# Norm statistics taken in the stage before, the bias outside the norm, a three-step refinement, gathers signalled per two tiles and the result stored in four pieces

## The chip, the core and the metric

The kernel runs on one core of one Trainium2 chip. The metric is the device time of one execution in microseconds (us), as the median of the runs shown. Durations inside the kernel come from one profiled execution.

## What is computed

Four layers, each of an attention block and a feed-forward block, both with a residual and a layer norm ahead, on a state x of 2 x 512 tokens with 256 columns. All of it is float32. In the names of the kernel:

- L0: attention of 16 heads of 64 over 2 x 1024 context tokens; then a mixture of 8 experts, of which each token uses its best two (`L0f`, gated by a sigmoid).
- L1: attention with one head of 256 and a mask; then a dense feed-forward with ternary weights and gelu (`L1f`), with output bias b2.
- L2: attention of 16 heads of 16 with an additive mask; then 8 experts, one for each token (`L2f`, relu).
- L3: attention of 16 heads of 64 without biases; then a shared expert and the best two of 8 experts (`L3s`, `L3f`, silu).

The norm subtracts the mean over the 256 columns and divides by the root of the variance plus 1e-5. After each attention of L0, L1 and L2 an output bias bo is added to the state as well.

## The kernel before, in words

The state `x` lies in SBUF as 8 tiles of 128 tokens by 256 columns. The program is a row of blocks; each block ends in a barrier of all engines, so a block is as long as its slowest engine. There are eight norm blocks, n0 to n7, one ahead of each attention (n0, n2, n4, n6) and of each feed-forward (n1, n3, n5, n7).

`layer_norm` is one such block. VectorE (DVE) runs `bn_stats` on each of 8 tiles, `bn_aggr` on each, adds epsilon (`ve`), waits for the square root `sd` of ScalarE (ACT), and makes one Newton step on 1/sd: reciprocal, square, times `ve`, then -0.5 and 1.5, then times r0. `link` counts each step into a semaphore on which VectorE itself waits. Then it writes the eight normalised tiles `xn`; TensorE (PE) turns them, two column blocks `k` by two halves, into four banks of PSUM; ScalarE copies the first half of each column block to `xnT` and VectorE the second. Between `xn` and these copies VectorE adds the bias to all of `x` (line 305), in the norms that have one: n0, n2, n3, n4.

What else sits in a norm block: in n1 and n5 the projections of keys or values for the last attention (`kv.project` on PE ahead of the transposes, `kv.take` on ACT on both sides of the square root); in n3 ACT first sums the magnitudes of the ternary weights; in n2 the DMA queue of SyncE (SP) issues the loads of the L1 attention, of its masks, and of the L1f weights, and then clears semaphores.

After a norm with an attention, the attention block starts. In L0 and L3 (`att.parted`) x and the weights are first split into two parts; in L1 TensorE waits for `q_zeroed`, which VectorE's memset of `sums` counts (line 1023); in L2 (`att.twice`) VectorE first makes `low_row`. The block ends with two additions of output projections to x, O0 and O1 (line 1108, two tiles each): with O0 open, tiles 0 to 3 are final, and after O0 tiles 4 and 5 are.

`routed_experts` ends so: GpSimd (POOL) gathers the expert outputs by token with 8 indirect DMAs for each choice c; VectorE waits for four of them at once (semaphores `gathered[c][half]`) and adds four tiles to x. The kernel's last block stores x, 1 MB, with one DMA.

```python
for j in range(TT):
    if j % 4 == 0:
        dve.wait_ge(gathered[c][j // 4], gathered_before[c] + 16 * TT // 2)
```

Of the kernel before, what the change touches and what calls it, by code (L numbers as in the profile page):

```python
# [17 lines left out]
F32 = mybir.dt.float32  # L18
# [5 lines left out]
ALU = mybir.AluOpType  # L24
# [3 lines left out]
P = 128  # L28
# [103 lines left out]
def build(nc, a, out):  # L132
    ctx = ExitStack()
    with ctx:
# [45 lines left out]
        token_no = sb("token_no", [P, TT])  # L180
        below = sb("below", [P, P])
# [61 lines left out]
        norms = {"calls": 0, "chain": 0, "bo": 0}  # L243
        ln_chain = sem("ln_chain")
        ln_bo_loaded = sem("ln_bo_loaded")
        ln_var_ready = sem("ln_var_ready")
# [5 lines left out]
        def layer_norm(name, bo=None, early=None, beside=None, kv=None):  # L252
# [5 lines left out]
            norms["calls"] += 1  # L258
            with ExitStack() as own:
                stats = sb(name + "_stats", [P, TT, 6], F32, own)  # L260
# [6 lines left out]
                bo_all = sb(name + "_bo", [P, D], F32, own)  # L267
                with nc.Block() as block:
# [10 lines left out]
                    def _(dve):  # L279
# [62 lines left out]


# [37 lines left out]
        def attention(att, norm, bo=None, first=False, early=None, ctx_parts=None, kv=None, split=None):  # L381
# [7 lines left out]
            with own:  # L389
# [77 lines left out]
                layer_norm(norm, bo=bo, early=first_of_all)  # L467
# [543 lines left out]
                def _(dve):  # L1011
                    if att.twice:
# [517 lines left out]


        def feed_forward(name, tiles, hid, gated, func, up, down, bias=False, beside=None, making=None,
                         routing=None):

# [842 lines left out]
```

## Time and profile before

| | |
|---|---|
| median of 3 runs | 2334.26 us (2333.29 to 2335.37) |
| the profiled execution's own time | 2335.36 us |
| its span in the trace | 2333.6 us |
| PE busy | 2066.2 us, 89% of the span |
| DVE busy | 1247.5 us, 53% |
| ACT busy | 975.7 us, 42% |
| POOL busy | 322.6 us, 14% |
| mean granted TensorE clock | 0.944 |

The span is what the trace covers; the execution's own time has 1.8 us more around it. Busy shares are means over stages with different limits.

### The profile page before, as it was taken

To read this page: it belongs to the slowest core of one execution; us is meant where nothing else is said; L and a number is where in the kernel's file an instruction comes from. 1 tells how busy PE (TensorE), PEld (TensorE's weight loads), DVE (VectorE), ACT (ScalarE), POOL (GpSimd) and SP (SyncE) were. 2 spreads that over 40 slices of the span, in tenths; PEclk is the share of its full clock that TensorE was granted. 3 is DMA by queue.
4 is the path that set the end of the run, shared out by engine and by line. 5 is a ranking of instruction groups with operands and counts; after the bars stand their busy time and mean duration, and the time that the engine had idled before them with its cause. 6 is when DMAs were issued, how large, how long until landed. Compare 5 with 4: busy or idle time off the path is not lost. (4 is left out here: it accounts for less than half of the span.)

```text
span 2333.6 us, 41028 instructions
## 1 busy us (share of the span) xinstructions
PE 2066.2 (89%) x14282; PEld 1574.9 (67%) x14283; DVE 1247.5 (53%) x2342; ACT 975.7 (42%) x1778; POOL 322.6 (14%) x360
## 2 busy tenths in 40 slices
PE   5999999999799696689999968759999999889994
PEld 3777777776688465556666646646767776779994
DVE  5555565555322465577777763145666766631111
ACT  3555445544332223356565642235565665211110
POOL 1111111111200200001110001021222221020002
PEclk9999999999999898889999988879999999899997
DMA  2400000002712710100000006331111110242311
GB/s 71 135 11 10 10 10 10 2 10 110 259 57 92 260 61 3 49 9 2 11 2 8 3 31 200 108 128 56 43 52 40 49 49 14 97 172 78 118 63 61
DMA packets 92721, 149.16 MB, mean 64 GB/s; under 512 B 11562, under 2 KB 68786, under 8 KB 88370
## 3 DMA queue, kind: packets, MB, share of 16 engines
q1 hardware_dynamic: 64984, 116.59, 14.9%
q10 hardware_dynamic: 23808, 20.98, 2.6%
q0 software_dynamic: 3840, 10.49, 1.4%
q8 instruction: 45, 0.74, 0.1%
q14 instruction: 44, 0.36, 0.1%
HBM read 103.33 MB, written 44.70 MB: 63 GB/s over the span
## 5 line engine op out<-in xcount | busy, mean ns | idle before, releaser
L763 PE MATMUL psum<-ident,L_prob 128*128 128x128 f32 x3136 | 426.1, 279 | 43.5 <-ACT L_probT L980 35.9
L763 PEld LDWEIGHTS psum<-ident,L_prob 128*128 128x128 f32 x3136 | 353.3, 142 | 156.3 <-ACT L_prob L914 76.3
L1040 DVE TENSOR_REDUCE L_negmax<-psum 128x1 f32<-128x1024 f32 x256 | 301.6, 1220 | 257.5 <-PE psum L718 257.5
L914 ACT ACTIVATE L_prob<-psum,L_negmax 128x1024 f32<-128x1024 f32 x256 | 283.6, 1112 | 285.3 <-DVE L_negmax L1040 285.3
L733 PE MATMUL psum<-L_probT,L_V 128*64 128x256 f32 (+2 forms) x3200 | 349.4, 389 | 5.1 <-ACT L_probT L980 5.1
L718 PE MATMUL psum<-L_K,L_Q 64*128 64x512 f32 (+1 forms) x2048 | 296.6, 418 | 15.1 <-ACT L_prob L914 7.8
L1188 DVE COPY L_probT<-psum 128x512 f32<-128x512 f32 x392 | 252.5, 685 | 74.7 <-PE psum L763 68.4
L733 PEld LDWEIGHTS psum<-L_probT,L_V 128*64 128x64 f32 (+2 forms) x3200 | 188.3, 131 | 137.1 <-issue 67.6
L980 ACT COPY L_probT<-psum 128x512 f32<-128x512 f32 x392 | 210.5, 585 | 138.3 <-PE psum L763 136.5
L718 PEld LDWEIGHTS psum<-L_K,L_Q 64*128 64x128 f32 (+1 forms) x2048 | 182.2, 188 | 78.3 <-issue 35.0
L914 ACT ACTIVATE L_prob<-L_prob,L_negmax 128x1024 f32<-128x1024 f32 x128 | 147.6, 1153 | 157.7 <-DVE L_negmax L1060 157.6
L1056 DVE CUSTOM_DVE_ANT_0 L_prob<-psum,L_mbias 128x1024 f32<-128x1024 f32 x128 | 156.7, 1224 | 42.3 <-PE psum L718 33.7
L1247 POOL TENSOR_TENSOR L_K<-L_k_raw,L_K 128x512 fp32r<-128x512 f32 x80 | 103.7, 1296 | 400.3 <-ACT L_K L906 400.1
L1877 PE MATMUL psum<-L3f_sortedT,L3f_up_sb 128*118 x1280 | 146.7, 277 | 7.6 <-issue 7.6
L1877 PEld LDWEIGHTS psum<-L3f_sortedT,L3f_up_sb 128*118 128x118 f32 x1280 | 146.0, 186 | 9.3 <-issue 8.2
L1229 POOL COPY L_rexp<-L_recip 128x256 f32<-128x256 f32 x84 | 34.3, 409 | 531.1 <-DVE L_recip L1117 522.2
L1912 ACT ACTIVATE L3f_gate<-psum 118x512 f32<-118x512 f32 x40 | 23.9, 597 | 191.4 <-PE psum L1877 191.4
L674 PE MATMUL psum<-L_wqkv,ctxT 128*128 128x128 f32 x768 | 98.6, 283 | 4.5 <-DVE L_V L1101 2.9
L674 PEld LDWEIGHTS psum<-L_wqkv,ctxT 128*128 128x128 f32 x768 | 92.4, 197 | 8.5 <-DVE L_V L1101 3.4
L1944 DVE TENSOR_TENSOR L3f_hidden<-psum,L3f_gate 118x512 f32<-118x512 f32 x40 | 27.7, 692 | 126.7 <-PE psum L1877 126.7
L1877 PE MATMUL psum<-L0f_sortedT,L0f_up_sb 128*128 x640 | 79.0, 284 | 10.8 <-issue 10.8
L1877 PEld LDWEIGHTS psum<-L0f_sortedT,L0f_up_sb 128*128 128x128 f32 x640 | 78.2, 200 | 13.1 <-issue 12.3
(353 smaller groups left out, 2724.3 us busy)
## 6 DMA issues: line engine op xcount, KB each, us to landing
L3f_up_sb<-in_L3f_up SPq DMA_DIRECT2D x8, 1888.0 KB
k_ahead<-ahead_stage ACTq DMA_DIRECT2D x32, 256.0 KB, 3.7
L0f_up_sb<-in_L0f_up SPq DMA_DIRECT2D x8, 1024.0 KB
v_ahead<-values_stage ACTq DMA_DIRECT2D x32, 256.0 KB, 3.4
L_k_raw<-k_ahead SPq DMA_DIRECT2D x16, 512.0 KB, 3.5
L_V<-v_ahead SPq DMA_DIRECT2D x16, 512.0 KB, 3.3
L_mraw<-in_L_mask SPq DMA_DIRECT2D x2, 2048.0 KB, 16.4
ctxT<-in_L3f_down SPq DMA_DIRECT2D x4, 944.0 KB
```

The costliest lines, as they stand in the source:

```text
L674: last = nc.tensor.matmul(FB[:, i * cols:(i + 1) * cols], ctxT[:, kt, b * SK + t * P:b * SK + (t + 1) * P], wqkv[:, kt, 2 * cols:3 * cols] ...
L718: last = nc.tensor.matmul(S[two][n][:, :], Q[r, b, i, t * P:(t + 1) * P], K[r, b, j, n * N:(n + 1) * N], start=(m == 0), stop=(m == len(pr ...
L733: last = nc.tensor.matmul(o, V[:, b, kt, (h * rows if ncc == 1 else c * P): ((h + 1) * rows if ncc == 1 else (c + 1) * P)], probT[:, hf, h ...
L763: last = nc.tensor.transpose(TR[i][:, j * P:(j + 1) * P], prob[:, s % att.probs, kt * P:(kt + 1) * P], ident[:])
L914: nc.scalar.activation(prob[:, s % att.probs, :], src, ACT.Exp, bias=negmax[:, s:s + 1], accum_out=sums[:, s:s + 1]).then_inc(prob_ready, 1)
L980: nc.scalar.copy(probT[:, hf, h, 4 * i:4 * i + 4, q * P:(q + 1) * P], TR[i][:, :].rearrange("p (k q) -> p k q", q=P)).then_inc(evacuated[i ...
L1040: nc.vector.tensor_reduce(negmax[:, s:s + 1], SPAN[s % 2], AX_X, ALU.max, negate=True).then_inc(max_ready, 1)
L1056: nc.vector.tensor_tensor_reduce(masked[:, s % att.probs, :], src, mb, 1.0, -3e38, ALU.add, ALU.max, top[:, s:s + 1]).then_inc(dve_chain, 1)
L1188: nc.vector.tensor_copy(probT[:, hf, h, 4 * i:4 * i + 4, q * P:(q + 1) * P], TR[i][:, :].rearrange("p (k q) -> p k q", q=P)).then_inc(evac ...
L1229: nc.gpsimd.tensor_copy(rexp[:], recip[:].unsqueeze(3).to_broadcast([P, 2, nh, rows])).then_inc(rsum_ready, 1)
L1247: ins = nc.gpsimd.tensor_tensor(K[:, b, 1, cut], k_raw[:, cut], K[:, b, 0, cut], ALU.subtract)
L1877: last = nc.tensor.matmul(dst[m][:, t, :], up[c][:, hf * half + t, k, m, :], sortedT[:, k, bass.ds(g * P, P)], start=(k == 0), stop=(k == ...
```

## The change

Five edits:

1. **Statistics.** `stats` is one tensor for the whole kernel. `token_stats` runs `bn_stats` on tiles whose x is final and notes them in `has_stats`; the norm runs only those that are missing. At the end of each attention VectorE takes tiles 0 to 3 ahead of O0 and 4, 5 ahead of O1. In L1f it takes each of tiles 0 to 6 behind its addition. In L0f and L2f it takes tiles 0 to 3 in the last choice, ahead of the addition of tile 4.
2. **Bias.** `layer_norm` only loads bo. The returned `add_bo` adds it to x later: in the first phase of the L0 attention behind the first two maxima, at the head of VectorE's program in the L1 and L2 attentions, and in L1f ahead of the first addition of a product.
3. **Refinement.** Two `scalar_tensor_tensor` take the place of three instructions.
4. **Gathers.** Four semaphores for each choice, one for two tiles.
5. **Store.** At the end of the L3f block SP stores two tiles at a time, each as soon as they are added; the last block is gone.

```diff
-                        for j in range(TT):
-                            last = nc.vector.bn_stats(stats[:, j, :], x[:, j, :])
-                        link(last)
+                        link(token_stats([j for j in range(TT) if j not in has_stats]))
+                        has_stats.clear()
...
-                        link(nc.vector.tensor_tensor(w[:], w[:], ve[:], ALU.mult))
-                        link(nc.vector.tensor_scalar(w[:], w[:], -0.5, 1.5, ALU.mult, ALU.add))
-                        link(nc.vector.tensor_tensor(r0[:], r0[:], w[:], ALU.mult))
+                        link(nc.vector.scalar_tensor_tensor(out=w[:], in0=w[:], scalar=-0.5, in1=ve[:],
+                                                            op0=ALU.mult, op1=ALU.mult))
+                        link(nc.vector.scalar_tensor_tensor(out=r0[:], in0=w[:], scalar=1.5, in1=r0[:],
+                                                            op0=ALU.add, op1=ALU.mult))
...
-                        if bo is not None:
-                            dve.wait_ge(ln_bo_loaded, 16 * norms["bo"])
-                            dve.wait_ge(ln_xn_ready, (n + 1) * TT)
-                            link(nc.vector.tensor_tensor(x[:], x[:], bo_all[:].unsqueeze(1).to_broadcast([P, TT, D]),
-                                                         ALU.add))
...
+            def add_bo(dve):
+                dve.wait_ge(ln_bo_loaded, 16 * norms["bo"])
+                nc.vector.tensor_tensor(x[:], x[:], bo_all[:].unsqueeze(1).to_broadcast([P, TT, D]),
+                                        ALU.add).then_inc(ln_bo_added, 1)
+                dve.wait_ge(ln_bo_added, norms["bo"])
...
                 @block.vector
                 def _(dve):
+                    if add_bo and not att.parted:
+                        add_bo(dve)
                     if att.twice:
...
                     if att.packed:
                         maxes(("first", None, 0), 1, 1, 0)
+                    if add_bo and att.parted:
+                        add_bo(dve)
                     phases(paired_phase if att.packed else phase, dve)
                     reciprocals(("last", None, 2 * G), 1, 2 * G * steps)
+                    dve.wait_ge(fill_taken, tail_fills)
+                    token_stats(range(TTB))
                     take(("O0",), tail_fills + 2, 1)
                     normalise(4 * G, tail_fills + 1)
+                    dve.wait_ge(fill_taken, tail_fills + 2)
+                    token_stats(range(TTB, TTB + 2))
                     take(("O1",), tail_fills + 3, 1)
...
+                        if h == 0 and add_bo:
+                            add_bo(dve)
                         for q in range(4):
                             n = h * 4 + q
                             dve.wait_ge(down_ready, n + 1)
                             nc.vector.tensor_tensor(x[:, n, :], x[:, n, :], bank[4 + q][:, 0:D],
                                                     ALU.add).then_inc(down_taken, 1)
+                            if last_of_layer and n < TT - 1:
+                                dve.wait_ge(down_taken, n + 1)
+                                token_stats([n])
...
+                    for q in range(4) if shared_expert else ():
+                        sp.wait_ge(added, (choices - 1) * TT + 2 * q + 2)
+                        sp.dma_start(out.rearrange("(j p) d -> p j d", p=P)[:, 2 * q:2 * q + 2, :],
+                                     x[:, 2 * q:2 * q + 2, :]).then_inc(x_stored, 16)
+                    if shared_expert:
+                        sp.wait_ge(x_stored, 64)
...
-                            if j % 4 == 0:
-                                dve.wait_ge(gathered[c][j // 4], gathered_before[c] + 16 * TT // 2)
+                            if j == 4 and c == choices - 1 and not shared_expert:
+                                dve.wait_ge(added, n_added + 4)
+                                token_stats(range(4))
+                            if j % 2 == 0:
+                                dve.wait_ge(gathered[c][j // 2], gathered_before[c] + 16 * TT // 4)
```

On VectorE, from the last additions of L0f through norm n2, this stands there before (`L0f_sortedT` is where the gathered rows lie, `n_w` and `n_r` the refinement):

```order
L1972 SCALAR_TENSOR_TENSOR x<-L0f_sortedT,weights,x 128x256 x16
L286 BN_STATS n_stats<-x 128x6 x8
L289 BN_AGGR n_mv<-n_stats 128x2 x8
L291 TENSOR_SCALAR n_ve<-n_mv 128x8
L294 RECIPROCAL n_r<-n_sd 128x8
L295 TENSOR_TENSOR n_w<-n_r 128x8
L296 TENSOR_TENSOR n_w<-n_w,n_ve 128x8
L297 TENSOR_SCALAR n_w<-n_w 128x8
L298 TENSOR_TENSOR n_r<-n_r,n_w 128x8
L300 TENSOR_SCALAR xn<-x,n_mv,n_r 128x256 x8
L305 TENSOR_TENSOR x<-x,n_bo 128x2048
L309 COPY xnT<-psum 128x512 x2
```

and this now:

```order
L2005 SCALAR_TENSOR_TENSOR x<-L0f_sortedT,weights,x 128x256 x12
L259 BN_STATS norm_stats<-x 128x6 x4
L2005 SCALAR_TENSOR_TENSOR x<-L0f_sortedT,weights,x 128x256 x4
L259 BN_STATS norm_stats<-x 128x6 x4
L297 BN_AGGR n_mv<-norm_stats 128x2 x8
L299 TENSOR_SCALAR n_ve<-n_mv 128x8
L302 RECIPROCAL n_r<-n_sd 128x8
L303 TENSOR_TENSOR n_w<-n_r 128x8
L304 SCALAR_TENSOR_TENSOR n_w<-n_w,n_ve 128x8
L306 SCALAR_TENSOR_TENSOR n_r<-n_w,n_r 128x8
L309 TENSOR_SCALAR xn<-x,n_mv,n_r 128x256 x8
L313 COPY xnT<-psum 128x512 x2
```

Four of the eight statistics have moved ahead of the last four additions, one of three small instructions is gone, and the bias is no longer between `xn` and the copies.

On VectorE where norm n2 ends and the L1 attention begins, before:

```order
L305 TENSOR_TENSOR x<-x,n_bo 128x2048
L309 COPY xnT<-psum 128x512 x2
L268 UNCONDITIONAL_BRANCH
L1010 UNCONDITIONAL_BRANCH
L1023 MEMSET L_sums 128x4
L1092 TENSOR_SCALAR L_Q<-psum,L_bqk 128x512 x2
```

and now:

```order
L309 TENSOR_SCALAR xn<-x,n_mv,n_r 128x256 x8
L313 COPY xnT<-psum 128x512 x2
L277 UNCONDITIONAL_BRANCH
L1021 UNCONDITIONAL_BRANCH
L349 TENSOR_TENSOR x<-x,n_bo 128x2048
L1036 MEMSET L_sums 128x4
L1105 TENSOR_SCALAR L_Q<-psum,L_bqk 128x512 x2
```

The bias has moved over the barrier and stands ahead of the memset that lets TensorE start.

On SP at the kernel's end, before (`result_by_slot` receives the expert outputs):

```order
L1823 DMA result_by_slot<-L3f_sorted_x 128x256
L1803 REGISTER_ALU
L1803 COMPARE_AND_BRANCH
L1719 UNCONDITIONAL_BRANCH
L2262 UNCONDITIONAL_BRANCH
L2264 DMA out_x<-x 128x8x256
L2261 UNCONDITIONAL_BRANCH
```

and now:

```order
L1847 DMA result_by_slot<-L3f_sorted_x 128x256
L1827 REGISTER_ALU
L1827 COMPARE_AND_BRANCH
L1859 DMA out_x<-x 128x2x256 x4
L1743 UNCONDITIONAL_BRANCH
```

One store in a block of its own has become four in the block before.

## Rows read from the trace of the kernel before

**Rows 1.** The page: granted clock in tenths, 40 slices.

```profile
PEclk9999999999999898889999988879999999899997
```

**Rows 2.** Timeline around norm n7: start, us, engine, line, what, [idle <-releaser].

```profile
1984.37 0.69 DVE L1108 TENSOR_TENSOR x<-x,psum 128x512 f32<-128x512 f32 x1 [1.29 <-PE psum L870]
...
1985.37 2.71 DVE L286 BATCH_NORM_STATS2 n_stats<-x 128x6 f32<-128x256 f32 x8 [0.32 <-PEq L389]
...
1989.68 0.17 DVE L296 TENSOR_TENSOR n_w<-n_w,n_ve 128x8 f32<-128x8 f32 x1
...
1989.88 0.17 DVE L297 TENSOR_SCALAR n_w<-n_w 128x8 f32<-128x8 f32 x1
...
1990.85 4.35 PE L339 MATMUL psum<-ident,xn 128*128 128x128 f32 x16 [6.52 <-DVE xn L300]
...
1995.24 0.69 DVE L309 COPY xnT<-psum 128x512 f32<-128x512 f32 x1 [1.01 <-PE psum L339]
```

**Rows 3.** The line of a scalar_tensor_tensor of this size: ns min/median/max, form.

```profile
L1393 DVE SCALAR_TENSOR_TENSOR weights<-L0f_total,L0f_second x1: 167/167/167, 586.8 to 586.8; 128x8 f32<-128x8 f32 x1
```

**Rows 4.** Timeline of norms n0 and n4, around the bias.

```profile
12.28 4.35 PE L339 MATMUL psum<-ident,xn 128*128 128x128 f32 x16 [12.28 <-DVE xn L300]
...
16.83 1.29 DVE L309 COPY xnT<-psum 128x512 f32<-128x512 f32 x2
...
962.91 3.97 PE L339 MATMUL psum<-ident,xn 128*128 128x128 f32 x16 [6.25 <-DVE xn L300]
...
965.13 2.29 DVE L305 TENSOR_TENSOR x<-x,n_bo 128x2048 f32<-128x2048 f32 x1
...
967.46 1.29 DVE L309 COPY xnT<-psum 128x512 f32<-128x512 f32 x2
```

**Rows 5.** Timeline: what norms n1, n2, n3 and n5 wait for.

```profile
569.28 0.21 ACT L320 ACTIVATE n_sd<-n_ve 128x8 f32<-128x8 f32 x1 [0.43 <-ACT ahead_stage L2158]
...
806.10 2.17 SPq L2227 DMA_DIRECT2D L1f_down_raw<-in_L1f_down  x1
...
904.20 0.20 DVE L294 RECIPROCAL n_r<-n_sd 128x8 f32<-128x8 f32 x1 [2.07 <-ACT n_sd L320]
...
1399.66 0.77 PE L2069 MATMUL psum<-values_w_high,again_ctx_high 128*128 128x512 f32 x1 [8.88 <-DMA again_ctx_low<-ctx_kept_low]
```

**Rows 6.** Timeline: first work of the L1 attention block.

```profile
810.86 0.06 DVE L1023 MEMSET L_sums<- 128x4 f32 x1 [6.03 <-PEq L268]
...
810.98 3.78 PE L657 MATMUL psum<-xnT,L_wqkv 128*128 128x512 f32 x4 [7.97 <-DVE L_sums L1023]
```

**Rows 7.** Timeline: the waits of VectorE that would cover the bias.

```profile
49.22 1.22 DVE L1040 TENSOR_REDUCE L_negmax<-psum 128x1 f32<-128x1024 f32 x1 [3.39 <-PE psum L718]
...
932.10 0.42 DVE L1691 TENSOR_TENSOR x<-x,psum 128x256 f32<-128x256 f32 x1 [0.98 <-PE psum L1616]
...
972.55 0.75 DVE L1068 TENSOR_SCALAR L_q_raw<-psum,L_bqk 128x512 f32<-128x512 f32 x1 [2.99 <-PE psum L657]
```

**Rows 8.** Timeline: last additions of the gathered rows in L2f and L3f.

```profile
1528.35 1.43 DVE L1976 TENSOR_TENSOR x<-x,L2f_sortedT 128x256 f32<-128x256 f32 x4 [4.11 <-DMA L2f_sortedT<-result_by_slot,take]
...
2326.78 1.67 DVE L1972 SCALAR_TENSOR_TENSOR x<-L3f_gathered_y,weights,x 128x256 f32<-128x256 f32 x4 [3.48 <-DMA L3f_gathered_y<-result_by_slot,take]
```

**Rows 9.** The store in the timeline; DMA issues: xcount, KB each, median us to landing.

```profile
2328.73 0.40 SPq L2264 DMA_DIRECT2D out_x<-x  x1
...
k_ahead<-ahead_stage ACTq DMA_DIRECT2D x32, 256.0 KB, 3.7
...
result_by_slot<-L0f_sorted_x SPq DMA_DIRECT2D x20, 128.0 KB, 1.7
...
out_x<-x SPq DMA_DIRECT2D x1, 1024.0 KB, 4.5
```

**Rows 10.** Windows: length, busy PE, PEld, DVE, ACT, POOL (instructions), PEclk, DMA, GB/s.

```profile
990.00:1003.00 13.00, 9.74 (x41) 7.35 (x42) 7.24 (x16) 5.98 (x11) 0.00 (x0) 0.51 0.00 0
...
1003.00:1016.00 13.00, 11.70 (x61) 6.81 (x59) 10.14 (x20) 8.41 (x15) 2.54 (x2) 0.97 0.01 1
```

More of the change, by code:

```diff
@@ L180, in build @@
         token_no = sb("token_no", [P, TT])
+        stats = sb("norm_stats", [P, TT, 6])
         below = sb("below", [P, P])
@@ L243, in build @@
         norms = {"calls": 0, "chain": 0, "bo": 0}
+        has_stats = set()
         ln_chain = sem("ln_chain")
         ln_bo_loaded = sem("ln_bo_loaded")
+        ln_bo_added = sem("ln_bo_added")
         ln_var_ready = sem("ln_var_ready")
@@ L250, in build, with token_stats, layer_norm @@
         ln_transposed = sem("ln_transposed")
-        def layer_norm(name, bo=None, early=None, beside=None, kv=None):
+        def token_stats(tiles):
+            for j in tiles:
+                has_stats.add(j)
+                last = nc.vector.bn_stats(stats[:, j, :], x[:, j, :])
+            return last
+        def layer_norm(name, bo=None, early=None, beside=None, kv=None, where=None):
             n = norms["calls"]
             norms["calls"] += 1
+            bo_all = sb(name + "_bo", [P, D], F32, where) if bo is not None else None
             with ExitStack() as own:
-                stats = sb(name + "_stats", [P, TT, 6], F32, own)
                 mv = sb(name + "_mv", [P, TT, 2], F32, own)
@@ L266, in layer_norm @@
                 w = sb(name + "_w", [P, TT], F32, own)
-                bo_all = sb(name + "_bo", [P, D], F32, own)
                 with nc.Block() as block:
@@ L341, in _ @@
                                 last.then_inc(ln_tr_ready, 1)
+            def add_bo(dve):
[3 more added lines that the diff above has]
+                dve.wait_ge(ln_bo_added, norms["bo"])
+            return add_bo if bo is not None else None
         class SplitWeights:
@@ L465, in first_of_all @@
                         early(sp)
-                layer_norm(norm, bo=bo, early=first_of_all)
+                add_bo = layer_norm(norm, bo=bo, early=first_of_all, where=own)
                 if att.packed:
@@ L1532, in feed_forward @@
         def feed_forward(name, tiles, hid, gated, func, up, down, bias=False, beside=None, making=None,
-                         routing=None):
+                         routing=None, add_bo=None, last_of_layer=True):
             mats = 2 if gated else 1
@@ L1692, in _ @@
                                                     ALU.add).then_inc(down_taken, 1)
+                            if last_of_layer and n < TT - 1:
+                                dve.wait_ge(down_taken, n + 1)
+                                token_stats([n])
         scattered = sem("ex_scattered")
-        gathered = [[sem(f"ex_gathered{c}_{half}") for half in range(2)] for c in range(2)]
+        gathered = [[sem(f"ex_gathered{c}_{pair}") for pair in range(4)] for c in range(2)]
         moved = {"scattered": 0, "gathered": [0, 0]}
@@ L1734, in routed_experts @@
                 for c in range(choices):
-                    moved["gathered"][c] += 16 * TT // 2
+                    moved["gathered"][c] += 16 * TT // 4
                 sorted_loaded = [shared(f"ex_sorted_loaded{i}") for i in range(parts)]
@@ L2233, in build @@
             (up, down), magnitudes, mean, making = ternary_weights(raw, tern_loaded, l1)
-            layer_norm("n3", bo="L1f_b2", beside=(magnitudes, mean))
+            add_b2 = layer_norm("n3", bo="L1f_b2", beside=(magnitudes, mean), where=l1)
             feed_forward("L1f", 8, P, False, ACT.Gelu, [up[:].rearrange("p (t k m h) -> p t k m h", t=8, k=KT, m=1)],
-                         [down[:].rearrange("p (t d) -> p t d", d=D)], bias=True, making=making)
+                         [down[:].rearrange("p (t d) -> p t d", d=D)], bias=True, making=making, add_bo=add_b2)
             end_stage()
@@ L2255, in shared_expert @@
                 route("L3f", "n7", "top2", eps=1e-8, inside=lambda routing:
-                      feed_forward("L3s", 8, 118, True, ACT.Silu, split.up, split.down, beside=beside, routing=routing))
+                      feed_forward("L3s", 8, 118, True, ACT.Silu, split.up, split.down, beside=beside, routing=routing,
+                                   last_of_layer=False))
         routed_experts("L3f", "silu", tiles=8, hid=118, choices=2, shared_expert=shared_expert, more=2,
                        down_place=ctxT[0:118].rearrange("p k t -> p (k t)").rearrange("p (c t d) -> p c t d", c=2, t=8))
-        with nc.Block() as block:
-            @block.sync
-            def _(sp):
-                sp.dma_start(out.rearrange("(j p) d -> p j d", p=P), x[:]).then_inc(x_stored, 16)
-                sp.wait_ge(x_stored, 16)
 def kernel(**inputs):
```

2 lines of the change are left out of this document (1 added, 1 removed).

## The prediction

> **What bounds the kernel now.** TensorE is busy for 89% of the span and the clock row shows nearly full speed almost everywhere [rows 1], so the attention and expert loops are limited by products that this change does not touch. What it touches are the seams: eight norm blocks, the ends of three expert stages, and the store. I read the timeline of each seam and asked one thing: which engine reaches the barrier last, and what held it? Norm n7 is the plain case [rows 2]: everything hangs on VectorE. Statistics 2.71 us for 8 tiles, the refinement in steps of 0.20 us, xn, then TensorE's transposes until 1990.85 + 4.35 = 1995.20, and a last copy that ends at 1995.93. TensorE has waited 6.52 us ahead of its transposes. A microsecond taken from this chain is a microsecond of the kernel. The same view of the other norms gives three kinds:
>
> - n0, n4, n6, n7: VectorE's chain to the end, as in n7.
> - n1, n3, n5: something else comes later than the statistics [rows 5]. In n1 the square root starts at 569.28 behind ScalarE's own copy of keys; in n3 VectorE waits 2.07 us for the square root, since ScalarE sums magnitudes first; in n5 TensorE stands at a product that waits for the load of `again_ctx` until 1399.66, and the transposes are behind it.
> - n2: SP is last. It issues its last load from 806.10 to 808.27, clears semaphores, and only then do the others leave: VectorE had been idle for 6.03 us when it starts the next block at 810.86 [rows 5, 6].
>
> **The change part by part.** The sum is made against the profiled execution (span 2333.6 us, own time 2335.36); the median of the runs is 1.1 us below that time, so I take the difference from the median.
>
> *Statistics.* One costs 2.71 / 8 = 0.34 us [rows 2]. Left in the norm are 8 in n0, 4 in n2 and n6, 1 in n4, 2 in n1, n3, n5 and n7. Saved where the chain is open: 7 in n4, 4 in n6, 6 in n7, 17 x 0.34 = 5.8 us. In n1, n3, n5 and n2: nothing, by the waits above. What they cost where they now stand: in the attention's end two statistics (0.7 us) go into the 1.29 us that VectorE waits ahead of the last addition [rows 2]; the four ahead of O0 lie in a still longer wait for the product of the output projection; in L1f 0.34 us each between additions that TensorE spaces wider; in the expert stages four (1.4 us) while the last gathers are under way, a wait of 4.11 us in L2f [rows 8]. Cost 0; without these covers at most 0.7 us in each of three attentions.
>
> *Refinement.* Three instructions at a pitch of 0.20 us become two [rows 2], and the new form at this size takes 0.167 us [rows 3], as the old ones. 0.20 us in each norm whose chain behind the square root is open: n0, n1, n3, n4, n6, n7, together 1.2 us. In n1 TensorE's key products end only just ahead of the first transposes, so its share may be 0.
>
> *Bias, what leaves the norm.* In n7 the last copy ends 0.73 us behind the last transpose. In n0 the transposes end at 12.28 + 4.35 = 16.63 and the copies, behind the bias, at 16.83 + 1.29 = 18.12, that is 1.49 us; in n4 966.88 and 968.75, 1.87 us [rows 4]. Gain 0.76 in n0, 1.14 in n4, and for n3, which has the same instructions as n0, 0.76: 2.7 us.
>
> *Bias, where it goes.* It takes 2.29 us [rows 4]. In L0 it stands ahead of maxima for which VectorE waits 3.39 us anyway; in L2 it stands, with 0.3 us of `low_row`, in the 2.99 us and the starting gap ahead of the first take of Q; in L1f it makes the addition at 932.10 (0.98 us of waiting) some 1.3 us late, but TensorE has a bank of its own for each of these four sums and is slower with the next ones than VectorE is with an addition and a statistic, so the lateness is made up within two of them [rows 7]. All three cost 0, with the L2 place nearest to failing (0.6 us to spare). L1 is different: TensorE has waited 7.97 us and starts on the memset [rows 6], and the bias now stands between the barrier and this memset. Nothing else can start TensorE, and norm n2 gives nothing back, as SP ends it. Cost 2.29 + 0.06 for its own wait = 2.35 us. I see no later wait for a transfer that would swallow it.
>
> *Gathers per two tiles.* Behind the last landing there are two additions in place of four: half of 1.67 us in L0f and L3f, half of 1.43 us in L2f [rows 8], together 2.4 us. In L2f and L0f SP also waits for the last store of values or keys, which could end the stage instead; lower bound 0.8 us (L3f alone).
>
> *Store.* Now it is issued 0.28 us behind the last addition (2328.45) and takes 4.5 us for 1024 KB [rows 8, 9]. The last piece has 256 KB. The nearest rows are 1.7 us for 128 KB to the same kind of memory and 3.7 us for 256 KB beside other traffic. Nothing else moves here but three earlier pieces, so I lie on the line from 1.7 us at 128 KB to 4.5 us at 1024 KB: 1.7 + 128 x 2.8 / 896 = 2.1 us. Gain 2.4 us, and 0.2 us for the barrier: 2.6 us, between 1.0 (with 3.7 us) and 3.0 (with 1.7 us). The Trainium skill speaks against small pieces: DMA: Bandwidth & Descriptors, section on the anatomy of one DMA, gives each about 2.0 us whatever its size plus its bytes at 436 GB/s. By this estimate 1 MB takes 4.4 us, as the row shows, and the last piece 2.6 us, and the sum below would be 0.5 us less.
>
> Sum: 5.8 + 1.2 + 2.7 - 2.35 + 2.4 + 2.6 = 12.3 us. Span 2321.3, median 2334.3 - 12.3 = **2322.0 us**, 0.5% less. A change of this kernel below about 0.2% (4.7 us) is not told from none.
>
> **The rivals.**
>
> - *A, the bias is not covered where I hide it.* If L0, L1f and L2 each pay 2.3 us, 6.9 us go: 2329. For it: only 0.6 us to spare in L2. Against: the waits in rows 7.
> - *B, another engine ends n4, n6 and n7.* SP issues loads and clears there too. If it takes 7 us of statistics and refinement: 2329. Against: in n2 six big loads made SP late, and the other norms have fewer.
> - *C, slower: TensorE at the lower clock for longer.* At the start of the L2 attention the granted clock is 0.51 for 13 us, its lower level of 1.2 GHz, and 41 matmuls run where the next 13 us hold 61 [rows 10]: 13 x (1 - 41/61) = 4.3 us lost. All seams move in time, and 2.3 us more of idleness stand ahead of L1. To reach 2339 (4.7 us above before) it takes 17 / 4.3 = 4 more such stretches, some 50 us. The three runs lie within 2.1 us, which speaks against such swings.
> - *D, the reverse.* TensorE's 6.52 us of idleness ahead of n7's transposes shrink by over 2 us, as those of n4 do, and one such stretch is spared: 2317.7. More seams lose idleness than gain it, so this has more chance than C. The Trainium skill (TensorE: Matmul & The Clock Gate, Part 1) has the clock fall with idleness and return with work.
> - *E, the four pieces go one after another.* The pairs are added about 2.5 us apart, since two gathers are issued in this time. If a piece takes 3.7 us and the last finds one still ahead of it, it ends 7.4 us behind its issue and not 2.1: 5.3 us less, 2327.3. Against: an issue occupies SP for 0.40 us only [rows 9], and the pieces ahead are issued while the last gathers are still on their way. The Trainium skill's fixed part of each transfer (the section named above) would be paid four times here, if they don't overlap.
>
> **How the numbers follow.** Forecast 0.64, with its own range 2319.5 to 2325 (n1's share, the two expert stages, 1.0 to 3.0 us for the store). A 0.08, B 0.09, C 0.04, D 0.10, E 0.05. From 2317 (D) to 2329 (E, and half of A and B) no more than 2 in 10 is left out. Faster by over 0.2% means below 2329.6: the forecast, D, E and half of A and B, less a little for several misses together, 0.86; A's and B's other half 0.10; slower 0.04.
>
> **What would show it.** In the timeline of the changed kernel: n7 from barrier to last copy 2.2 us shorter, n6 1.6, n4 3.7, n0 1.0, n3 1.0; n1 and n5 the same within 0.3; n2 the same, and then a bias of 2.29 us ahead of the memset and TensorE's first product that much later behind the barrier. Two additions and not four behind the last gather. The store issued about 1.1 us earlier and landing in 2.1 us. It would be wrong if SP or ScalarE stood last in n4, n6 or n7, if the take of Q in L2 came late, or if the stretches at the lower clock changed in number.

## The result and the profile after

The changed kernel takes 2313.07 us (median of 6 runs, 2311.74 to 2320.7), the kernel before beside it 2334.82 (6 runs, 2331.33 to 2342.7): ratio 0.9917, interval 0.9896 to 0.9938. It is faster, by 19.4 us by this ratio (21.8 us between the two medians) where I had forecast 12.3, and the median lies under my range (2317 to 2329). The profiled execution took 2311.74 us, span 2310.0, against 2335.36 and 2333.6.

The same two kernels were timed again beside the experiments. I use the means of all runs below: before 2333.6 us (109 runs, standard error 0.4), after 2316.0 us (20 runs, 1.2). The difference is 17.6 us, with 2.5 either way at 95%. So some 2 us of the first result were chance, and the forecast is about 5 us short. The mean of before differs between the six groups of runs that make up the 109, from 2332.1 to 2335.9, so differences of 1 to 2 us between kernels say nothing.

The clock row, against [rows 1], looks as before:

```profile
PEclk9999999999999798889999988779999999899997
```

The norm n7 as it now is, in the timeline, to be read against [rows 2]:

```profile
1970.12 0.75 DVE L259 BATCH_NORM_STATS2 norm_stats<-x 128x6 f32<-128x256 f32 x2 [0.32 <-PEq L400]
...
1972.46 0.17 DVE L304 SCALAR_TENSOR_TENSOR n_w<-n_w,n_ve 128x8 f32<-128x8 f32 x1
1972.67 0.17 DVE L306 SCALAR_TENSOR_TENSOR n_r<-n_w,n_r 128x8 f32<-128x8 f32 x1
...
1973.43 4.34 PE L343 MATMUL psum<-ident,xn 128*128 128x128 f32 x16 [4.35 <-DVE xn L309]
...
1977.81 0.69 DVE L313 COPY xnT<-psum 128x512 f32<-128x512 f32 x1 [1.01 <-PE psum L343]
```

Two statistics stand where eight stood, two refinement steps where three did. From the statistics to the last copy it was 10.56 us and is 8.38: 2.18 less. TensorE's wait is 4.35 us, not 6.52. The head of L1, against [rows 6], and the last additions and the store, against [rows 8, 9]:

```profile
803.44 2.29 DVE L349 TENSOR_TENSOR x<-x,n_bo 128x2048 f32<-128x2048 f32 x1 [8.18 <-PEq L277]
805.80 0.06 DVE L1036 MEMSET L_sums<- 128x4 f32 x1
805.91 3.78 PE L668 MATMUL psum<-xnT,L_wqkv 128*128 128x512 f32 x4 [11.39 <-DVE L_sums L1036]
...
810.61 1.98 PE L668 MATMUL psum<-xnT,L_wqkv 128*128 128x512 f32 x4 [0.92 <-DVE L_Q L1105]
```

```profile
2303.46 0.88 DVE L2005 SCALAR_TENSOR_TENSOR x<-L3f_gathered_y,weights,x 128x256 f32<-128x256 f32 x2 [1.24 <-DMA L3f_gathered_y<-result_by_slot,take]
...
2306.52 0.88 DVE L2005 SCALAR_TENSOR_TENSOR x<-L3f_gathered_y,weights,x 128x256 f32<-128x256 f32 x2 [2.18 <-DMA L3f_gathered_y<-result_by_slot,take]
...
out_x<-x SPq DMA_DIRECT2D x4, 256.0 KB, 2.4
```

The bias is where I said, and TensorE's wait grew. Behind the last gather stand two additions of 0.88 us together. The last addition ends at 2307.40, the span 2.6 us later (before: 2328.45 and 5.15 us).

### Where the time went

I laid the starts of all 14,282 matmuls of a trace over those of before and added up the distances between neighbours, in the norms (with the stage ends beside them) and elsewhere. In the last column is the time from TensorE's last product to the end. The three columns leave out the 12 to 13 us up to TensorE's first product. Us, one execution each:

```
kernel                     span    norms  elsewhere   end
before                    2333.6   136.4   2151.6    32.8
before, again             2338.3   135.8   2156.4    33.3
before, moved buffers     2328.8   136.6   2146.7    32.8
after                     2310.0   129.1   2139.7    29.0
after, again              2321.8   129.7   2151.3    28.4
after, third              2312.0   129.2   2141.5    28.8
```

The norms repeat to 0.8 us. "Elsewhere" moves by 10 to 12 us between executions of one program. The first two profiles differ by 11.9 us there, the second profile of after and the first of before by 0.3. Read from the one pair alone, this chance would have looked like a cause. It is the speed of TensorE's products: the same 14,282 keep it busy for 2066.2, 2076.3 and 2063.4 us in the three traces of before, and for 2057.1, 2070.2 and 2062.1 us in those of after. In b_tail, a kernel whose L0 has the instructions of before, the first products are these, above, and those of another execution of before below:

```profile
24.89 0.63 PE L626 MATMUL psum<-L_x_high,L_w_low 128*128 128x512 f32 x1
26.37 0.50 PE L626 MATMUL psum<-ctx_high,L_w_high 128*128 128x512 f32 x1 [0.84 <-DVE L_q_raw L1068]
26.71 0.39 PE L626 MATMUL psum<-ctx_low,L_w_high 128*128 128x512 f32 x1
...
31.25 2.05 PE L674 MATMUL psum<-L_wqkv,ctxT 128*128 128x128 f32 x16 [0.78 <-ACT L_k_raw L885]
```

```profile
32.56 0.63 PE L626 MATMUL psum<-ctx_high,L_w_low 128*128 128x512 f32 x1
33.96 3.78 PE L674 MATMUL psum<-L_wqkv,ctxT 128*128 128x128 f32 x16 [0.78 <-ACT L_k_raw L885]
38.53 3.78 PE L674 MATMUL psum<-L_wqkv,ctxT 128*128 128x128 f32 x16 [0.78 <-DVE L_V L1101]
43.10 1.65 PE L718 MATMUL psum<-L_K,L_Q 64*128 64x512 f32 x12 [0.78 <-DVE L_V L1101]
```

The same 16 products take 2.05 us or 3.78: the level of 2.4 GHz comes at 26 us in one execution and not before 42 us in the other.

### The profile page after: what moved, and what is told of

The parts are those of the page before. It is cut to its first block and busy times, and to the rows that moved or that the text cites. A ratio compares the mean times of both kernels' runs of the same rounds, so it can differ in the third digit from the quotient of the medians.

```text
span 2310.0 us, 41007 instructions
## 1 busy us (share of the span) xinstructions
PE 2057.1 (89%) x14282; PEld 1566.4 (68%) x14283; DVE 1247.0 (54%) x2334; ACT 974.5 (42%) x1778; POOL 321.6 (14%) x360
## 5 line engine op out<-in xcount | busy, mean ns | idle before, releaser
L1907 PE MATMUL psum<-L0f_sortedT,L0f_up_sb 128*128 x640 | 78.2, 283 | 10.8 <-issue 10.8
```

The lines of the kernel that those rows point to most:

```text
L1907: last = nc.tensor.matmul(dst[m][:, t, :], up[c][:, hf * half + t, k, m, :], sortedT[:, k, bass.ds(g * P, P)], start=(k == 0), stop=(k == ...
```

## The experiments

Means of all runs of a kernel, with the standard error in brackets; against before (2333.6) or after (2316.0). An interval of 95% is about twice the standard error to either side.

### One part at a time: b_stats, b_bias, b_tail

```diff
 b_stats: before, and
+    token_stats(range(TTB))          # and at the other places of the change
 b_bias: before, and
-    link(nc.vector.tensor_tensor(x[:], x[:], bo_all ...))      # in the norm
+    add_bo(dve)                                                # in the next stage
 b_tail: before, and
-    ).then_inc(gathered[c][j // 4], 16)
+    ).then_inc(gathered[c][j // 2], 16)      # and the store in four pieces
```

> The kernel before with only the early statistics. My term for it is 5.8 us (7 tiles in n4, 4 in n6, 6 in n7 at 0.34 us). Theory one (the seams gave what I forecast and the rest is TensorE's clock): the seams gain 5.8 us in the trace, and the time differs from before by 5.8 us plus what the stretches at the lower clock change in length, at about a third of a microsecond per microsecond, so somewhere between 3 and 12 us faster; the time that TensorE is busy carries the difference to 5.8. Theory two (a term of mine was too small, most likely this largest one): 11 us or more, with TensorE's busy time unchanged within 1 us.

> The kernel before with only the bias moved out of the norms. My terms: 2.7 us gained in n0, n3 and n4, 2.35 us lost ahead of the memset in L1, so 0.35 us faster. Theory one: the trace shows just these two, and the time lies within 4 us of before on either side, by the clock at the start of L0 and of L1. Theory two (the bias costs nothing in L1, or gives more than I said): 2.7 us faster or more with TensorE's busy time unchanged within 1 us.

> The kernel before with only the gathers signalled per two tiles and the store in four pieces. My terms: 2.4 and 2.6 us, together 5.0 us. The last 3.4 of them lie behind TensorE's last product, where no clock can change them; the 1.6 us in L0f and L2f shift what follows. Theory one: 5 us faster, up to 4 us more or less by the clock. Theory two (L0f's stage gained 4.6 us and not 0.84 because the gathers themselves are worth more): 8 to 9 us faster, with the gain inside L0f's last 10 us.

Measured: b_stats 2325.0 (1.2), 8.6 us faster (ratio 0.9964, 0.9949 to 0.9979); b_bias 2332.8 (1.1), 0.8 faster (0.9989, 0.9970 to 1.0008); b_tail 2326.0 (1.2), 7.6 faster (0.9966, 0.9950 to 0.9983). In their traces the norms (counted as above) take 5.5 us less, 0.7 more and 1.3 less. The terms for the same stretches are 5.8 less, 0.45 more (L1's 2.35 less n0's 0.76 and n4's 1.14; n3's copies lie outside the count) and 1.55 less. b_tail's end is 29.1 us: 3.7 less, where I had 3.4. b_stats and b_tail lie 3 us beyond their terms, b_bias does not. With errors of 1.3 us, no single one proves more than the term. All three lie in the ranges of theory one, which were wide. Theory two for b_tail is out: from the last product of L0f to the first of L1 its trace is 1.1 us shorter than the mean of three of before, near the term of 0.84 and not 4.6. With the 1.2 us of the refinement the three parts add up to 18.2 us, and all edits together gave 17.6.

### Filler for TensorE: a_warm, a_dense

```diff
                         pe.wait_ge(ident_made, 2)
+                        for _ in range(8):     # a_dense: 12, then 9 behind the variance, 24 at the end of n2
+                            nc.tensor.transpose(bank[0][:, 0:P], ident[:], ident[:])
```

> The kernel after, with 8 transposes of the identity ahead of the 16 real ones in each norm, into the bank that the real ones then overwrite: TensorE has work while it waits for xn. In the trace of the kernel after some 88 us at the lower clock follow the eight norms. Theory one (idle TensorE brings these stretches, and they cost a third of their length): the fillers shorten them, 8 to 29 us faster than after, so about 2284 to 2305. Theory two (the clock has nothing to do with the waits in the norms): 0 to 3 us slower than after, about 2314, since 8 fillers take 2.2 us at the upper level and fit into each wait but n4's, where 3.8 us are left.

> The kernel after with more filler on TensorE in each norm: 12 transposes of the identity from the barrier on, 9 more once the variance is known, and 24 behind the last copy of n2. The 8 of the run before (1.06 us of work at 0.13 us each) left two gaps of 1 and 2.4 us in n7 and changed nothing: the low stretch behind n7 was there again. Theory one (idle TensorE brings the low stretches, it only has to be closed up): low stretches behind n2, n4, n6 and n7 shrink by half or more, 10 us faster than after or more. Theory two (they come from something that a filler of identities does not change): the stretches stay, and the time is the same or up to 5 us slower, since the 9 behind the variance end after xn is ready where the clock is low (0.24 us each).

a_warm took 2315.9 us (1.5, 5 runs), as after and as theory two had it: its 8 fillers take 1.06 us in n7, with 1.05 us of pause ahead and 2.14 behind. a_dense took 2329.1 us (1.3), 13 us slower than after. The fillers shortened the transposes behind them (3.35 to 3.47 us and not 4.35 in n4, n6 and n7). Up to 990 us this shows in no lead that is clear of chance: the trace of a_dense is there 4.6 us ahead of the second trace of after, 0.9 ahead of the third and 4.1 behind the first. From 990 to 1240 us, in the attention of L2, where nothing was edited, it loses 10.8 us against the second and 14.2 and 14.4 against the others, which is the whole difference:

```profile
1234.01 1.06 PE L783 MATMUL psum<-ident,L_prob 128*128 128x128 f32 x8 [1.91 <-ACT L_probT L1000]
1241.58 1.65 PE L738 MATMUL psum<-L_K,L_Q 32*128 32x512 f32 x6 [6.50 <-issue]
```

```profile
q8 instruction: 4, 0.07, 1.5%
q14 instruction: 3, 0.02, 0.6%
```

At the turn of the loop over the groups TensorE stands for 6.50 us (6.19 at the turn before), waiting for nothing that the profile shows, and in the 20 us around it q8, a queue that carries instructions, moves four packets (the second fence: the transfers from 1225 to 1245 us), as it does around the turn before. In after, around the same turn, q8 moves none and the longest pause is 1.91 us. Of the 192 fillers 129 stand ahead of this loop and move its code. That the turn waits for code is how I read it; I ran nothing that moves code and nothing else. The Trainium skill (Runtime: NRT & Kernel Launch, Instruction fetch mechanics) says that a taken branch whose target is not among the instructions at hand must fetch it before execution goes on. These rows fit that and don't prove it; if it is so, its price here is 6.2 and 6.5 us. Both theories missed, since neither had the loop's turns in it.

### The head of L1: a_l1late, a_l1late_2, a_l1twice

```diff
-                    if add_bo and not att.parted:
+                    if add_bo and att.twice:          # L2 alone
                         add_bo(dve)
...
                         nc.vector.memset(sums[:], 0.0).then_inc(q_zeroed, 1)
+                        add_bo(dve)
 a_l1twice: as after, and behind add_bo(dve)
+                    nc.vector.tensor_tensor(xn[:], x[:], ones[:, 0:1]..., ALU.add)
```

> The kernel after with the bias of L1 behind the memset that starts TensorE, not ahead of it. My term: 2.35 us faster, with TensorE's first product of L1 2.3 us sooner behind the barrier. Rival (the clock refunds it: there TensorE comes from 11 us of idleness and stands at the lower level for some time after the barrier whatever it does, so that 2.3 us more of waiting are 2.3 us less of slow work): the trace shows the first product 2.3 us sooner, but the tenth microsecond behind it only some 1.2 us sooner, and the time is 0 to 1.5 us shorter.

> The kernel after with the bias of L1 behind the memset, again: six runs gave 2315.9 with a standard error of 3.1 us, against 2316.3 for after, which tells nothing yet between a gain of 0 and one of 2.35 us. Theory one (in this stretch at the lower clock the wait for the bias is given back by faster work behind it): the means of the two kernels over all runs lie within 1.5 us. Theory two (my term of 2.35 us holds): this one is 2 to 2.5 us faster than after.

> The kernel after with a second operation of the bias's size (2.3 us, into xn, which nothing reads there) ahead of the memset in L1. In the kernel after the first product of L1 comes 2.3 us later behind the barrier than before, but the second group of four products takes 1.98 us and not 3.78. Theory one (the level rises at a time that does not wait for these products, so waiting in that stretch is free until the products stand wholly behind it): of the next 2.3 us about 1 us is given back, since after's first group still takes 3.78 us, and the kernel is 0.5 to 1.5 us slower than after. Theory two (waiting costs what it takes): 2.3 us slower.

a_l1late over all its runs: 2317.1 us (1.8, 14 runs), after 2316.0 (1.2). The 2.35 us don't appear: it is 1.1 us slower, with a standard error of 2.2, so the times alone exclude neither theory. The traces tell them apart:

```profile
808.12 3.78 PE L668 MATMUL psum<-xnT,L_wqkv 128*128 128x512 f32 x4 [9.04 <-DVE L_sums L1036]
812.86 3.78 PE L668 MATMUL psum<-xnT,L_wqkv 128*128 128x512 f32 x4 [0.95 <-DVE L_Q L1106]
```

The wait ahead of the first group is 9.04 us and not 11.39, but the second group is slow, 3.78 us and not 1.98 (granted clock during this group 0.50, in after 1.00). Of the six traces with the bias once ahead of the memset (after three times, b_bias, a_pad7, a_warm) all have the fast second group; of nine without it and with SP's late barrier (before twice, b_null, b_tail, b_stats, b_n7 twice, a_l1late twice) one has. So the bias there costs 2.35 us, and 1.8 us of it come back by the clock. A second operation of that size (a_l1twice) is not refunded: 2321.1 us (1.2), 5.1 more than after (standard error 1.7).

```profile
818.21 3.78 PE L669 MATMUL psum<-xnT,L_wqkv 128*128 128x512 f32 x4 [13.81 <-DVE L_sums L1041]
```

Its first group starts after 13.81 us of waiting, and its second took 3.67 us (granted clock 0.53). I had expected 0.5 to 1.5; theory two's 2.3 is nearer. So it is not waiting as such that brings the upper level to the second group: 9.04 us of wait had the slow one, 11.39 the fast one, 13.81 the slow one again. What sets this stays open.

### The loads that end n2: a_l1both, a_l1all, a_l1all_2

```diff
 a_l1both: a_l1late, and
-                    if early:                    # in n2
+                    if early and G > 1:
                         early(sp)
+                    if early and G == 1:         # in the attention of L1
+                        early(sp)
 a_l1all: and ahead of that, with n2's loop cut to b = 0
+                        sp.dma_start(K[:, 1, :, :], k_second[1]) ...; load_mask(sp, 1); sp.dma_start(V[:, 1, :, :], ...)
```

> As the one with the bias behind the memset, and the two loads of the weights of L1f issued inside the L1 attention and not in norm n2. They take SP 3.5 and 2.2 us there, and SP ends n2. If SP is what ends n2, as the prediction has it, the barrier comes 5.7 us sooner and the kernel is 5 to 8 us faster than after, bias included. If something else ends it (the clears, ScalarE, a landing), under 3 us. Next in line would be the transfer of the mask or of keys and values for L1, issued last: then the wait moves into L1 and the gain is 2 to 3 us.

> As the kernel with the bias of L1 behind the memset and the loads for L1f inside the L1 attention (2308.2 us, six runs), and beside it K, mask and V of the second half of the batch are issued there too and not in n2. In n2 SP had V's issue for 3.4 us ahead of that of wo. The barrier should come when VectorE's last copy of n2 is done, 2.0 us sooner than in that kernel, so 2 us faster: about 2306. Rival: these 2 us fall into the stretch at the lower clock, so that TensorE starts sooner and works slower: under 1 us. Other rival: the second half's transfers are late, and the gain is lost in the middle of L1.

> The fastest kernel so far once more (2305.6 us, six runs): with ten more runs the interval of its gain over after should exclude zero; 9 to 12 us faster than after.

a_l1both: 2309.7 us (2.3), ratio to before 0.9897 (0.9871 to 0.9922). a_l1all: 2304.8 us (1.3, 12 runs), ratios 0.9878 and 0.9878. That is 11.1 us faster than after (standard error 1.8), and beats both kernels. Both came out as expected: a_l1both is 6.3 us faster than after (5 to 8 expected), a_l1all near the 2306 expected. The barrier of n2 now lets VectorE go on 0.4 us behind its last copy:

```profile
791.17 0.57 SPq L472 DMA_DIRECT2D L_wo<-in_L_wo  x1
...
795.82 0.69 DVE L313 COPY xnT<-psum 128x512 f32<-128x512 f32 x1 [1.01 <-PE psum L343]
796.79 0.33 SPq L569 DMA_DIRECT2D L_K<-k_second  x1
...
796.99 3.63 PE L673 MATMUL psum<-xnT,L_wqkv 128*128 128x512 f32 x4 [1.20 <-DVE L_sums L1041]
...
801.57 1.98 PE L673 MATMUL psum<-xnT,L_wqkv 128*128 128x512 f32 x4 [0.95 <-DVE L_Q L1111]
```

TensorE waits 1.20 us where it waited 11.39, so SP had ended n2, as read from [rows 5], and the second group is fast as well.

### Is n7 worth more than its seam? a_pad7, b_n7, b_n7_2

```diff
 a_pad7: after, and ahead of the statistics of n7
+                        if n == 7:
+                            for _ in range(6):
+                                last = nc.vector.bn_stats(spare_stats[:], x[:, 0, :])
+                                link(last)
 b_n7: before, and in the end of the attention
+                    if nm == "L3":
+                        token_stats(range(TTB))        # and the two of the other half
```

> The kernel after with six spare statistics ahead of the two real ones in n7, each followed by a wait for it, so that n7 is as long as before or a little longer (2.1 to 2.6 us on VectorE's chain). What it tells apart: in the four traces with early statistics the 57 us behind n7 cost 1.0 to 2.3 us less than in the kernel before, in the two without (b_bias, b_tail) 0.1 us more and 0.4 us less. Theory one (TensorE's longer idleness ahead of n7's transposes keeps the clock at the lower level for longer behind them): the time is 4 to 4.6 us above that of after, and the low stretch behind n7 is 20 us and not 14. Theory two (it was luck of the executions): 2.1 to 2.6 us above after, and the work behind n7 costs the same as in after.

> The kernel before, with early statistics for n7 alone: six of the eight in the end of the L3 attention, everything else as before. The term is 6 statistics at 0.34 us, 2.05 us. Theory one (the shorter idleness ahead of n7's transposes also spares part of the low stretch behind them, worth 1.7 us by the profile of the run with spare statistics): the seam of n7 2.1 us shorter, the 57 us behind it 2 us shorter, and the mean of the runs 3.5 to 4.5 us below before. Theory two (the term alone): 2.05 us, nothing behind n7.

> The kernel before with early statistics for n7 alone, again. The first 12 runs gave 2335.4 where the 21 runs of before in the same call gave 2332.4, though its trace has n7 2.0 us and the work behind it 1.0 us shorter. Theory one (unlucky executions): the new mean is 1 to 4 us below before. Theory two (the offset is real): again 1 to 4 us above.

a_pad7: 2321.7 us (1.9), 5.7 more than after (standard error 2.2) for 2.8 us of seam: more than the seam, but by 1.3 standard errors only. Windows of 10 us from the first product behind n7, of a_pad7 and of after (columns as in [rows 10]):

```profile
1993.30:2003.30 10.00, 10.00 (x40) 9.25 (x41) 4.12 (x32) 2.40 (x3) 0.00 (x0) 0.50 0.96 340
2003.30:2013.30 10.00, 10.00 (x44) 7.78 (x43) 5.76 (x11) 2.02 (x4) 0.00 (x0) 0.99 0.29 85
```

```profile
1978.82:1988.82 10.00, 10.00 (x46) 8.83 (x47) 4.44 (x33) 2.62 (x4) 0.00 (x0) 0.66 0.95 340
1988.82:1998.82 10.00, 10.00 (x45) 7.72 (x43) 6.62 (x12) 2.17 (x4) 0.00 (x0) 1.00 0.29 86
```

The clock is the lower level (0.50) for the whole first window of a_pad7 and leaves it within that of after, with 46 matmuls and not 40. Over all traces the 57 us behind n7 take 1.7 us less than in the first trace of before where the statistics are early (0.8 to 2.3, 12 traces) and 0.2 less where n7 is long (0.6 less to 0.2 more, 6). So 1.5 us come with the shorter wait, in the mean: among the 12 some gain near 1.0 us and some near 2.4. This part of theory one held in the traces.

b_n7 should then be 3.5 us faster. Its traces show n7 2.0 us shorter, and 1.0 and 2.3 us behind it. And yet it took 2335.5 us (1.0, 24 runs), 1.9 slower than before in all its runs (standard error 1.1) and 3.2 slower than the 44 runs of before that were timed beside it (1.2). Both theories were wrong: the gain is missing beyond doubt, and a loss is likely. Its two traces have the loss 750 us ahead of the edit's effect, at the turns of the loop of L2; b_n7 above, before below:

```profile
1240.72 1.23 DVE L1063 CUSTOM_DVE_ANT_0 L_prob<-psum,L_mbias 128x1024 f32<-128x1024 f32 x1 [0.15 <-issue]
...
1242.80 0.08 DVE L1063 DVE_READ_ACCUMULATOR2_ANT L_top<- 128x1 f32 x1 [0.86 <-issue]
...
1245.05 1.94 PE L770 MATMUL psum<-ident,L_prob 128*128 128x128 f32 x8 [3.52 <-ACT L_probT L987]
```

```profile
1241.67 0.08 DVE L1056 DVE_READ_ACCUMULATOR2_ANT L_top<- 128x1 f32 x1
...
1242.57 1.22 DVE L1056 CUSTOM_DVE_ANT_0 L_prob<-psum,L_mbias 128x1024 f32<-128x1024 f32 x1 [0.63 <-issue]
...
1243.92 1.06 PE L763 MATMUL psum<-ident,L_prob 128*128 128x128 f32 x8 [2.71 <-ACT L_probT L980]
```

Behind the turn VectorE pauses once more for nothing that the profile shows: in before for 0.63 us, behind the first maximum, where ScalarE already has its work; in b_n7 for 0.86 us, one instruction earlier, ahead of reading this maximum, for which ScalarE and then TensorE wait. TensorE's pause is 3.52 us and not 2.71, and its clock falls: the same 8 transposes take 1.94 us and not 1.06. From 1003 to 1250 us both traces of b_n7 take 7.7 and 8.3 us more than the first of before (the second of before 4.5 more, b_null 1.9), about 6 us over their mean. This fits the miss, 3 gained and 6 lost, but it is read from two traces: b_stats and b_bias, which have the shorter pauses of TensorE (2.7 to 2.8 us), take 4.5 and 4.6 us more than the first of before there too, so part of the 6 is the chance of single executions. The pause of VectorE is set by the program: it stands ahead of the second maximum (0.6 to 0.9 us) at both turns of all five traces without the bias edit and without the edit of b_n7, one instruction earlier at both turns of both traces of b_n7, and in b_bias and all traces of after it is gone (0.18 us). That after gains time by this is not shown.

### The kernel before, again: before_again, b_null; and after: a_again, after_3

```diff
 b_null: before, and
+        stats = sb("norm_stats", [P, TT, 6])      # never used
```

> The kernel before once more, for its profile. The first profile of it and that of the kernel after differ by 11.9 us outside the norms and behind them, the second profile of after by 0.3 us. If executions of one program differ by this much through TensorE's clock, this profile differs from the first by several us as well, at L0's first 60 us and in the stretch from 550 to 780 us, and by under 0.2 us in the norms and in the last 30 us.

> The kernel before with nothing changed but one small unused buffer of 48 numbers per partition, which moves the places of all later buffers. It executes the same instructions. Theory one (a kernel's time is its instructions plus the luck of single executions, which averages out): the mean is that of before within 2 us. Rival (a kernel has an offset of its own of several us that has nothing to do with its instructions, which would explain why early statistics for n7 alone came out 2 us slower than before over 12 runs): it lies 2 us or more away from before.

> The kernel after, unchanged, in many more runs. Its six runs so far lie from 2311.7 to 2320.7 and the 26 of the kernel before from 2326.4 to 2341.7, so one execution says little within 5 us. Theory one (the sum of my terms, 12.3 us, is right for what the edits do themselves, and the profiled execution of after had luck with TensorE's clock): the median of many runs comes out at 2317 to 2320, near the sum of the three single parts (9.2, 3.2 and 8.1 us, and about 1 for the refinement). Theory two (the parts each give more than their term): the median stays within 2312 to 2316.

> The kernel after, a third time, to narrow its mean: 12 runs give 2316.3 with a standard error of 1.2 us. With another ten the error is 0.9 us. My terms as forecast put it at 2334.5 less 12.3, 2322.2; with n7's spared stretch (2 us), the tail's 0.8 us and L1's 2 us of refund at 2317.4.

before_again: one execution, 2340.0 us; the first 60 us 2.3 longer, the norms 0.6 shorter (not under 0.2), 550 to 780 us 0.2 shorter (not several), the end 0.5 longer. b_null: 2333.8 us (1.6), 0.2 more than before in all its runs and 1.7 more than those timed beside it (standard error 1.9). So the places of buffers have no effect that shows. By the times alone b_null and b_n7 are not told apart either (1.7 us, standard error 1.9); that b_n7's loss comes with its instructions rests on the pauses in the traces, which b_null has as before. a_again and after_3: 2317.6 and 2315.5, ratios 0.9926 (0.9905 to 0.9947) and 0.9930 (0.9905 to 0.9955). The first lies in the range of its theory one (2317 to 2320), the mean of all 20 runs, 2316.0, at the upper end of theory two's.

## Why the prediction was wrong

By its own steps, all from the trace of after unless said:

- *Statistics, refinement, bias leaving.* Right. n0 1.0 us shorter (forecast 1.0), n1 0.2, n3 1.2 (1.0), n7 2.2 (2.2), n6 1.4 (1.6). n4 3.4, not 3.7, since its transposes take 4.35 us and not 3.97: with the bias there the copies ended 5.84 us behind the start of the transposes in either case, so 0.38 us of this term were never to be had. n2 and n5 unchanged within 0.5.
- *Bias, where it goes.* Hidden in L0, L1f and L2, as said (in after VectorE still waits for TensorE behind it: 2.13 us in L0, 1.06 in L1f, 1.11 in L2); rival A did not come. In L1 the mechanism was right, 2.35 us ahead of the memset, and **the term was mis-sized**: I charged all of it, and 1.8 us come back, as the second group of products then runs at the upper level. It did so in all six traces that have the bias once ahead of the memset; why there and not in a_l1twice is open.
- *Gathers and store.* Forecast 3.4 us behind TensorE's last product, measured 4.1 (from 32.7, the mean of 7 traces with the old tail, to 28.7, of 13 with the new). The store gave 2.55 of 2.6 and lands in 2.4 us and not 2.1, the additions 0.8. The 2.6 us that the prediction takes for this piece from the Trainium skill (DMA: Bandwidth & Descriptors, anatomy of one DMA) come from a fit that the section gives for transfers issued by GpSimd, and this one is issued by SyncE; the trace decides. The other 0.7 lies among the gathers; I have not traced it. Rival E did not come. Nor did B: n4, n6 and n7 gave their terms.
- *"A microsecond taken from this chain is a microsecond of the kernel."* **This step failed.** I set the clock to nothing in the sum and kept it as rival D with a chance of 0.10, at 4.3 us for one stretch. It is no rival but a part of each seam looked at: behind n7 2.2 us of seam carried 1.5 more by 12 traces, and in a_pad7, where the long wait is back, 1.1 of them are gone again. D's place was right and its size too large. C, the reverse, did not come.

The terms as measured give 0.96 + 0.2 + 1.2 + 3.4 + 2.1 (n6 with L2f) + 2.2 + 4.1 - 1.4 (L0f's end, n2 and the head of L1) = 12.8 us. With 1.8 and 1.5 for the clock it is 16.1, of the 17.6 +- 2.5 measured. The two terms of the clock are read from traces: no difference of times proves either alone. What is left is within the error. It may hold a share of L2's loop turns: from 1003 to 1250 us three traces of after have -0.2, 3.2 and -0.2 us against the first of before, three of before 0, 4.5 and 1.9. This stays open. The first median's further 2 us were chance.

A 0.2% bound for "no change" was right for many runs only: single executions of before lie between 2322.8 and 2346.4 us.

## What to carry to other kernels

Price an edit in a seam twice: the wait itself, and the products behind it at the clock they will have; here one wait of 2.35 us ahead of products at the lower level cost 0.55, and 2.2 us less ahead of others gave 3.7. Before a gain "elsewhere" is explained, profile the same kernel twice: here the seams repeat to under 1 us and the rest moves by 10. And an edit can change the turns of loops that it does not touch; look there for waits with no releaser before blaming the edit.

## What the runs showed of the hardware

- The clock row doesn't show every slow stretch. From 18 to 40 us of before it says full speed (1.00), and the products there take 0.63 us each, 0.39 when fast:

```profile
18.00:40.00 22.00, 14.02 (x47) 10.44 (x48) 7.46 (x8) 9.67 (x11) 5.72 (x5) 1.00 0.05 17
```

- At the turns of the loop of L2 TensorE pauses for up to 2.9 us in after, and for 6.2 and 6.5 us with 129 matmuls more ahead of the loop. VectorE pauses there for 2.1 to 2.5 us, and in before for 0.6 to 0.9 us more a few instructions on; this second pause came one instruction earlier in b_n7 and not at all where the bias had moved.
- 21 identity transposes ahead of the real ones in n2 made those 16 take 3.47 us (a_dense), 4.35 in after. 8 of them, with a pause of 2.14 us behind (n7 of a_warm), did not: 4.45 us there, 4.34 in after.
